# Four-layer convolution and attention kernel: attention weights turned inside the layer's own block, a second pair of banks for some row maxima, another order in the S5 layer, and pre-added norm sums in the last layer

## What was changed

- Attention: the separate block for the weights is gone. x is loaded first, then the weights into space of `heads` and `probs`, which the layer uses only later; the weights are turned and split in the layer's own block, between the steps of the first group norm, over 8 PSUM banks instead of 4. Engines no longer wait for the fills at their start. Staging and the loads of heads 0 and 1 are in another order.
- Attention loop: 6 of the 64 row-score tiles of a batch (in heads 1 and 2) go to a second pair of banks, so that their matmuls need not wait for the maximum before.
- S5: the scaling of the second norm is put into the middle of the next input's rotation, ahead of the next statistics; TensorE does the second norm's sums of squares two tiles earlier.
- Last layer: VectorE adds the three tiles of h and of its squares, so each norm sum is one matmul instead of three.

```diff
 N = HEADS * UNITS
 RING, SLOTS, LAG = 4, 4, 2
 PAIRS = HEADS // 2
-ALL_FILLED = 6
+ALL_FILLED = 7
 USED = 2 * HEAD + 16
...
+qkv_rows = heads[:, :, :].rearrange("p a b -> p (a b)")[:, 0:3 * CT * C].rearrange("p (r c) -> p r c", c=C)
+proj_rows = probs[:, :, :].rearrange("p a b -> p (a b)")[:, 0:CT * HEADS * 64].rearrange("p (m h d) -> p m h d", m=CT, d=64)
 inv_row = nc.dram_tensor("inv_row", [2, T], F32).ap()
...
+high_kept = signal("high_kept")
+low_kept = signal("low_kept")
+TURNS = [(t, name) for t in range(CT) for name in ("k", "q", "v")] + [(pair, "proj") for pair in range(PAIRS)]
+SPLITS, BANKS_OF_GROUPS = 3 * CT, 2
+BANKS_OF = [m_psum[:, n, 0:C] for n in range(4)] + [o_psum[:, n, 0:C] for n in range(2)] + [s_psum[:, n, 0:C] for n in range(2)]
+OTHER_PAIR = [(1, 3), (1, 5), (1, 7), (2, 1), (2, 3), (2, 5)]
+def other_pair(g, tile, i):
+    return i is not None and (g - AHEAD, tile) in OTHER_PAIR
+def pair_of(other):
+    return m_psum[:, 2:4, :] if other else m_psum[:, 0:2, :]
...
 sp.dma_start(xin[:, :], whole(slice(0, 1))).then_inc(x_loaded, 16)
+for part in range(3):
+    sp.dma_start(qkv_rows[:, CT * part:CT * (part + 1), :],
+                 w_qkv[C * part:C * (part + 1)].rearrange("(r p) c -> p r c", p=P)).then_inc(w_loaded, 16)
+sp.wait_ge(filled.sem, filled.at(1))
+for m in range(CT):
+    sp.dma_start(proj_rows[:, m, :, 0:HEAD], w_proj.rearrange("(p m) (h d) -> m p h d", m=CT, d=HEAD)[m]).then_inc(w_loaded, 16)
+sp.dma_start(proj_b[:, :], b_proj.rearrange("(p t) -> p t", t=CT)).then_inc(w_loaded, 16)
 sp.wait_ge(filled.sem, filled.at(ALL_FILLED))
 for p in range(EARLY):
     stage(p, 0, None)
-    if p == 3:
+    if p == 5:
         load_head(0, None)
+    if p == 7:
         load_head(1, None)
-    if p == 7:
-        sp.wait_ge(head_loaded[0], 80)
-        load_head(2, None)
+sp.wait_ge(head_loaded[0], 80)
+load_head(2, None)
 for g in range(AHEAD):
     place_max(g, None)
...
 def _(pool):
+    pool.memset(proj_rows, 0.0).then_inc(filled.next(), 1)
     for tile, value in ((k_lo[:, :, :], 0.0), (k_hi[:, :, :], 0.0), (q_all[:, :, :], 0.0), (v[:, :, :, HEAD:64], 1.0)):
         pool.memset(as_f32(tile), value).then_inc(filled.next(), 1)
     pool.memset(inv_wide[:, :], 0.0).then_inc(filled.next(), 1)
-    pool.wait_ge(filled.sem, filled.at(5))
+    pool.wait_ge(filled.sem, filled.at(6))
     pool.memset(as_f32(k_lo[32:64, :, :]), 1.0).then_inc(filled.next(), 1)
     assert filled.count == ALL_FILLED
...
 group_rstd(None)
+for n, (part, name) in enumerate(TURNS):
+    act.wait_ge(turned.sem, turned.at(n + 1))
+    target = proj_w[:, part, :] if name == "proj" else weights[name][0][:, part, :]
+    nc.scalar.copy(target, BANKS_OF[n % BANKS]).then_inc(high_kept.next(), 1)
 for p in range(EARLY):
     split(p, 0, None)
...
 dve.sem_inc(*pair_done.lead())
 dve.sem_inc(*o_added.lead())
 dve.sem_inc(*y_made.lead())
-dve.wait_ge(filled.sem, filled.at(ALL_FILLED))
 def measure(n, i):
     if n == 0:
     dve.wait_ge(rows_made.sem, rows_made.at(row(g, tile, i), i))
     if tile == 0 and i is not None:
         dve.wait_ge(max_placed[g % 2], head_total(g - 2, i, 16))
-    nc.vector.tensor_reduce(maxima[:, g % 2, tile:tile + 1], m_psum[:, 0:2, :].rearrange("p a b -> p (a b)"),
+    source = pair_of(other_pair(g, tile, i)).rearrange("p a b -> p (a b)")
+    nc.vector.tensor_reduce(maxima[:, g % 2, tile:tile + 1], source,
                             AX.X, ALU.max, negate=True).then_inc(rows_max.next(), 1)
...
     split_low(t, None)
+for n, (t, name) in enumerate(TURNS[:SPLITS]):
+    high, low = weights[name]
+    dve.wait_ge(high_kept.sem, high_kept.at(n + 1))
+    nc.vector.tensor_tensor(low[:, t, :], BANKS_OF[n % BANKS], as_f32(high[:, t, :]), ALU.subtract).then_inc(low_kept.next(), 1)
 for p in range(8):
     split(p, 0, None)
 for tile in range(KEYS):
     row_max(0, tile, None)
-    if tile in (2, 5):
-        split(8 + (tile == 5), 0, None)
+    if tile in (1, 3):
+        split(8 + (tile == 3), 0, None)
 for tile in range(KEYS):
     row_max(1, tile, None)
...
 pe.sem_inc(*weighed.lead())
-pe.wait_ge(filled.sem, filled.at(ALL_FILLED))
+def turn(n):
+    part, name = TURNS[n]
+    if n == 0:
+        pe.wait_ge(w_loaded, 16 * 7)
+    if n == BANKS_OF_GROUPS:
+        pe.wait_ge(gn_var.sem, gn_var.at(1))
+    if n >= BANKS:
+        pe.wait_ge(high_kept.sem, high_kept.at(n - BANKS + 1))
+        pe.wait_ge(low_kept.sem, low_kept.at(n - BANKS + 1))
+    for m in range(CT):
+        if name == "proj":
+            source = proj_rows[:, m, 2 * part:2 * part + 2, :].rearrange("p a b -> p (a b)")
+        else:
+            source = qkv_rows[:, CT * ("q", "k", "v").index(name) + m, part::CT]
+        ins = nc.tensor.transpose(BANKS_OF[n % BANKS][:, m * P:(m + 1) * P], source, const["ident"])
+    ins.then_inc(turned.next(), 1)
 def groups(i):
...
         pe.wait_ge(xn_ready.sem, xn_ready.at(CT, i))
-        pe.wait_ge(gn_var.sem, gn_var.at(1, i))
+        pe.wait_ge(rows_max.sem, rows_max.at(row(OTHER_PAIR[-1][0] + AHEAD, OTHER_PAIR[-1][1], i), i))
 elif p >= 2:
     pe.wait_ge(qk_low.sem, qk_low.at(p - 1))
...
     pe.wait_ge(head_loaded[g % 2], head_total(g, i, 80))
-if i is not None or tile > 0 or g > 0:
-    pe.wait_ge(rows_max.sem, rows_max.at(row(g, tile, i) - 1, i))
+place, other = (g - AHEAD, tile), other_pair(g, tile, i)
+if other and place == OTHER_PAIR[0]:
+    pe.wait_ge(qk_low.sem, qk_low.at(piece(PIECES - 1, 0, i), i))
+    pe.wait_ge(gn_var.sem, gn_var.at(1, i))
+elif other:
+    before = OTHER_PAIR[OTHER_PAIR.index(place) - 1]
+    pe.wait_ge(rows_max.sem, rows_max.at(row(before[0] + AHEAD, before[1], i), i))
+elif i is not None or tile > 0 or g > 0:
+    behind = 2 if i is not None and ((place[0], tile - 1) if tile > 0 else (place[0] - 1, KEYS - 1)) in OTHER_PAIR else 1
+    pe.wait_ge(rows_max.sem, rows_max.at(row(g, tile, i) - behind, i))
 for half in range(2):
-    ins = nc.tensor.matmul(m_psum[:, half, :], q_all[:, g % SLOTS, tile::KEYS],
+    ins = nc.tensor.matmul(pair_of(other)[:, half, :], q_all[:, g % SLOTS, tile::KEYS],
                            k_hi[:, g % SLOTS, cols_of(half)], start=True, stop=True)
 ins.then_inc(rows_made.next(), 1)
...
 groups(None)
+for n in range(len(TURNS)):
+    turn(n)
 pe.wait_ge(xn_ready.sem, xn_ready.at(CT))
-pe.wait_ge(gn_var.sem, gn_var.at(1))
+pe.wait_ge(low_kept.sem, low_kept.at(SPLITS))
+pe.wait_ge(high_kept.sem, high_kept.at(len(TURNS)))
+pe.wait_ge(filled.sem, filled.at(ALL_FILLED))
 for p in range(8):
     for t in range(CT):
         project_qk(p, 0, t, None)
 for tile in range(KEYS):
     row_scores(0, tile, None)
-    if tile in (2, 5):
+    if tile in (1, 3):
         for t in range(CT):
-            project_qk(8 + (tile == 5), 0, t, None)
+            project_qk(8 + (tile == 3), 0, t, None)
 pe.wait_ge(qk_low.sem, qk_low.at(EARLY))
...
 nc.vector.tensor_tensor(more[1], re, sin[0], ALU.mult).then_inc(turned_in.next(), 1)
 dve.wait_ge(turned_in.sem, turned_in.at(base + 2, i))
 nc.vector.tensor_tensor(to[0], to[0], more[0], ALU.add).then_inc(turned_in.next(), 1)
+if between is not None:
+    between()
 dve.wait_ge(u_product.sem, u_product.at(TILES * half + 4, i))
 nc.vector.tensor_tensor(to[2], one, cos[1], ALU.mult).then_inc(turned_in.next(), 1)
...
     centre(norm1, f1[i % 2], averaged1, centred1, i + 2)
+scale_second = (lambda: scale(norm2, y, inv_made2, scaled2, i)) if here else None
 if after:
-    turn_in(i + 1, 1)
+    turn_in(i + 1, 1, scale_second)
+elif here:
+    scale_second()
+if third:
+    scale(norm1, f1[i % 2], inv_made1, scaled1, i + 2)
 if batch(i + 3):
     moments(i + 3)
-if here:
-    scale(norm2, y, inv_made2, scaled2, i)
-if third:
-    scale(norm1, f1[i % 2], inv_made1, scaled1, i + 2)
 if after:
     scan(i + 1, 0)
...
     fill_b(i + 1, 0, 2, TILES)
+    fill_b(i + 1, 1, 0, 1)
 if third:
     sums(norm1, norm_psums[0], hid[:, 0, :], summed_x1, averaged1, i + 2)
 if after:
-    fill_b(i + 1, 1, 0, TILES)
+    fill_b(i + 1, 1, 1, 2)
 if here:
     sums(norm2, norm_psums[1], z[:, 0, :], summed_sq2, varied2, i)
+if after:
+    fill_b(i + 1, 1, 2, TILES)
 if third:
     sums(norm1, norm_psums[0], hid[:, 0, :], summed_sq1, varied1, i + 2)
...
+def add_tiles(tile, half, first, summed):
+    at = half_of(v[:, 0, :], half)
+    nc.vector.tensor_tensor(at, first, half_of(tile[:, 1, :], half), ALU.add).then_inc(summed.next(), 1)
+    dve.wait_ge(summed.sem, summed.now(i))
+    nc.vector.tensor_tensor(at, at, half_of(tile[:, 2, :], half), ALU.add).then_inc(summed.next(), 1)
 maximum(0)
 gap(0)
...
         nc.vector.scalar_tensor_tensor(at, gates[n], 0.5, at, ALU.mult, ALU.mult).then_inc(h_made.next(), 1)
+    dve.wait_ge(h_made.sem, h_made.at(ITEMS + CT * (half + 1), i))
+    add_tiles(h, half, half_of(h[:, 0, :], half), h_summed)
 sum_side(1, 3)
 mix(0, i)
 for half in range(2):
     dve.wait_ge(averaged.sem, averaged.at(half + 1, i))
     norm.vector_centre(h, half).then_inc(centred.next(), 1)
 add_side(1)
+for half in range(2):
```

(19 more changed lines are left out.)

## The program it belongs to

```python
# layer 0: attention, 8 heads of 48
qkv = einsum('oc,bchw->bohw', w_qkv, x)
att = softmax(q * d**-0.5 @ k.T); out = att @ v
out = einsum('oc,bchw->bohw', w_proj, out) + b_proj
# layer 1: S5
fx = layernorm(u); Bu = B_bar @ fx; xs = scan(lam_bar, Bu)
y = gelu(2*real(Cc @ xs) + D*fx) + fx
fy = layernorm(y); z = fy @ W_enc.T
y = (z1 * gelu(z2)) @ W_dec.T + fy
# layer 2: depthwise 7x7, 5x3, 3x5 and separable convolutions
# layer 3: RWKV and a 3x3 convolution
h = r * (wkv_scan(k, v) + flip(wkv_scan(flip(k), flip(v)))) * 0.5
mu = mean(h, -1); var = mean((h - mu)**2, -1)
hn = (h - mu) * rsqrt(var + 1e-05) * ln_g + ln_b
y = leaky(bn(conv3x3(x)));  out = (hn @ Wo.T) * gamma_g + y * gamma_s
```

## Where the time went without the edit

| what | value |
|---|---|
| time, median of 3 runs | 4696.08 us (4695.15 to 4696.87) |
| profiled execution, its own time and its span | 4696.8 us, 4695.2 us |
| PE, DVE, ACT, POOL busy | 90%, 66%, 49%, 29% of the span |
| attention's start, 0 to 137 us | PE busy 66.8 us |
| attention's loop, 137 to 2190 us | PE 1892.4, DVE 1385.6, ACT 1336.5 us |
| last layer, 3400 to 4695 us | PE 1275.7, DVE 990.5, ACT 613.1 us |
| granted TensorE clock: 0 to 57.7, 137 to 2190, 3400 to 4695 us | 0.75, 0.97, 1.00 |
| S5's VectorE add of a half tile (z<-z,y, 128x512) | mean 692 ns |
| S5's TensorE fill of the next input's second half (24 matmul records) | 10.46 us |

### Profiler output for the unedited kernel

The page is one execution under the profiler, slowest core; times in us unless marked ns, Lnnn a source line. Parts: engine busy times, 40 slices in busy tenths (PEclk is TensorE's granted clock), DMA queues, the critical chain, the costliest instruction groups (busy, mean ns, idle before and its releaser), DMA issues. The chain is left out here.

```text
span 4695.2 us, 47829 instructions
## 1 busy us (share of the span) xinstructions
PE 4220.4 (90%) x13579; PEld 2587.8 (55%) x13579; DVE 3099.2 (66%) x3176; ACT 2286.7 (49%) x3613; POOL 1339.5 (29%) x993
## 2 busy tenths in 40 slices
PE   4999999999999999578999994895699999999999
PEld 3777777777777768333444441785344444444444
DVE  3767575757676767567776663243678778768777
ACT  1767686868585858333322221211345445444543
POOL 1657585757584857120000001110000000000000
PEclk7999999999999999779999997998799999999999
DMA  3233333333333323211111012234200110110110
GB/s 104 71 93 93 92 108 95 91 91 92 95 93 89 96 81 102 87 40 41 41 41 41 37 44 79 61 103 145 83 5 35 40 40 0 40 40 0 40 40 13
DMA packets 116311, 308.02 MB, mean 66 GB/s; under 512 B 47056, under 2 KB 48720, under 8 KB 106528
## 3 DMA queue, kind: packets, MB, share of 16 engines
q1 hardware_dynamic: 110848, 294.50, 20.0%
q0 software_dynamic: 3840, 11.01, 1.0%
q10 hardware_dynamic: 1440, 0.16, 0.0%
HBM read 198.24 MB, written 106.85 MB: 65 GB/s over the span
## 5 line engine op out<-in xcount | busy, mean ns | idle before, releaser
L491 POOL TENSOR_TENSOR probs_lo<-probs,probs_hi 128x512 fp32r<-128x512 f32 x848 | 1170.4, 1394 | 680.0 <-ACT probs L533 658.4
L593 DVE TENSOR_REDUCE maxima<-m_psum 128x1 fp32r<-128x1024 f32 x528 | 645.4, 1222 | 376.4 <-PE m_psum L733 375.5
L532 ACT ACTIVATE probs_hi<-s_psum 128x512 fp32r<-128x512 f32 x1024 | 613.3, 599 | 402.7 <-PE o_psum L762 240.0
L2292 PE MATMUL psum<-mixes,conv_t 128*128 128x512 f32 x1728 | 751.2, 593 | 0.0
L533 ACT ACTIVATE probs<-s_psum 128x512 f32<-128x512 f32 x1024 | 608.9, 595 | 0.0
L2292 PEld LDWEIGHTS psum<-mixes,conv_t 128*128 128x128 f32 x1728 | 327.8, 190 | 409.5 <-issue 409.5
L746 PE MATMUL s_psum<-q_all,k_hi 128*128 128x512 f32 x1026 | 428.4, 418 | 15.5 <-ACT probs L533 15.2
L762 PE MATMUL o_psum<-probs_lo,v 128*112 128x512 f32 x1024 | 410.6, 401 | 4.4 <-DVE probs_lo L669 3.9
L733 PE MATMUL m_psum<-k_hi,q_all 128*128 128x512 f32 x1056 | 361.1, 424 | 56.0 <-DVE maxima L593 45.1
L747 PE MATMUL s_psum<-q_all,k_lo 128*128 128x512 f32 x1026 | 406.3, 396 | 0.0
L757 PE MATMUL o_psum<-probs_hi,v 128*112 128x512 f32 x1024 | 405.6, 396 | 0.0
(11 more groups left out here) (308 smaller groups left out, 6576.5 us busy)
## 6 DMA issues: line engine op xcount, KB each, us to landing
xin<-in_x SPq DMA_DIRECT2D x17, 1536.0 KB, 7.3
xin<-x SPq DMA_DIRECT2D x17, 1536.0 KB, 6.9
k_hi<-k_rows_hi SPq DMA_DIRECT2D x134, 192.0 KB, 3.4
xres<-x SPq DMA_DIRECT2D x16, 1536.0 KB, 7.2
xb<-x SPq DMA_DIRECT2D x4, 4096.0 KB, 16.6
k_rows_hi<-stage_hi SPq DMA_DIRECT2D x54, 256.0 KB, 2.1
k_rows_lo<-stage_lo SPq DMA_DIRECT2D x54, 256.0 KB, 2.3
q_rows_hi<-stage_hi SPq DMA_DIRECT2D x52, 256.0 KB, 2.1
```

The costliest lines, as they stand in the source:

```text
L491: pool.tensor_tensor(probs_lo[:, u % RING, :], probs[:, u % RING, :], as_f32(probs_hi[:, u % RING, :]), ALU.subtract).then_inc(pool_low.ne ...
L532: nc.scalar.activation(probs_hi[:, u % RING, :], s_psum[:, u % 2, :], ACT.Exp, scale=SCALE)
L593: nc.vector.tensor_reduce(maxima[:, g % 2, tile:tile + 1], m_psum[:, 0:2, :].rearrange("p a b -> p (a b)"), AX.X, ALU.max, negate=True).th ...
L2292: ins = nc.tensor.matmul(bank, conv_w[:, t, down, factor, m * P:(m + 1) * P], mixes[:, factor, t, down:down + S, :].rearrange("p a b -> p ...
```

## Expected

TensorE was taken to set the loops' time (90% busy) and a serial chain the start. Start 28, attention loop 18, S5 28 and last layer 50 sum to 124 us less: 4572 us, between 4545 and 4602.

## On the chip

Run time went down by 2.4%.

The changed kernel takes 4582.15 us (median of 4 runs, 4581.92 to 4584.95); the kernel before took 4695.61 us beside it. The ratio is 0.976 with a 95% interval of 0.9743 to 0.9776: 113.5 us less. The profiled execution has a span of 4580.3 us against 4695.2, 114.9 us less.

A forecast was written before the change was run, and what follows sets the result against it.

The forecast's parts named there:

- Last layer: forecast 50: Last layer: a third of the norm-sum matmuls left, 56.7 of TensorE's 85.0 us go, less 6 us for VectorE's adds: 50 us.
- 6 us for VectorE's eight adds a batch: Last layer: eight adds of about 0.69 us, 5.5 us a batch, mostly hidden in VectorE's 40.7 us wait; 6 us taken off.
- Start: forecast 28: Kernel start: x first, no wait for fills, projection near 33 us instead of 57.7, 24 us less; head order 4 more.
- The 4 us for the better order of the head loads: Kernel start: heads loaded in a better order give some 4 us beyond the 24 us from the earlier projection.
- Attention loop: forecast 18: Attention loop: TensorE waits 28 us for row maxima; the second pair of banks covers heads 1 and 2, counted 18 us.
- S5: forecast 28: S5 layer: of TensorE's 52.5 us wait for scaled y before the encoder, about 28 us come back through earlier squares and scaling.
- The other side: Last layer and S5: adds fall into the h-to-projection chain, S5 lists wait on each other; gains eaten, about 4705 us.

## Afterwards

### Why the prediction was right, and which terms were off

The forecast was 4572 us, 4545 to 4602, faster with 0.97; measured were 4582.15 us against 4695.61, 113.5 us less where 124 were forecast. The time came within the range. Two of the four terms were too large, by 17 us together, and the other two too small, by 6, so part of the errors cancelled.

**Main cause.** The kernel is faster because TensorE, which sets the loops, lost work, waits and falls of its clock, and because the serial start lost two things that stood in its way, the separate block for the weights and the wait for Pool's fills. Put back one at a time, the four parts cost: the last layer's norm sums 54.9 us (4637.02), the attention's start 28.8 us (4610.94), S5's orders 16.0 us (4598.19), the second pair of banks 12.8 us (4594.92); together 112.5 of 113.5 us, each known to some 3 us only, as the start of one and the same code varies by that much.

**Last layer: forecast 50, measured 54.9.** The mechanism was right: one matmul for three, on an engine that was busy nearly all the time there. The norm sums' busy time went from 85.0 to 30.1 us, and all of these 54.9 us reached the end. The term was mis-sized where I took off 6 us for VectorE's eight adds a batch. They cost nothing: with the adds kept and the norm matmuls done three times over, the kernel took 4636.25 us, against 4637.02 with neither the adds nor the saving. VectorE had waited 40.7 us for the sums' means and 55.6 us for the scale factors, and the adds filled that. Little of this reserve is left: those waits are now 0.0 and 1.3 us. The gain is 54.9 and not two thirds of 85.0, which is 56.7, because the matmuls that stayed cost 30.1 us, 1.8 more than a third.

**Start: forecast 28, measured 28.8 (30.4 to the loop's begin in the traces).** The step from "x is asked for at 26.8 us and the statistics wait for Pool's fills until 42.6" to a first projection near 33 us was right: it is at 32.6. The 4 us for the better order of the head loads came as 5.3 between the first projection and the loop, where one wait of TensorE of 9.0 us for a row maximum went; the order alone was not put back. One thing in the chain I had not seen: the scaling of x took 5.00 us in place of 2.26, as it now runs beside a fill. It was made up by x landing at 9.95 us, where I had said about 12. Pool's fill runs from 17.04 to 20.54 us, and one of the three scalings, which began at 17.53, took 3.558 us where the other two took 0.8. The Trainium skill (SBUF — State Buffer, section "Who interferes with whom") says that VectorE, in some modes of such instructions, and GpSimd (Pool) need the same pair of ports, which one instruction holds to its end. By that rule the scaling waits out the fill and then takes its own 0.8 us, to 21.3 us; the trace agrees, as it ended at 21.1.

**Attention loop: forecast 18, measured 12.8.** The step that failed was to count the waits for a row maximum that go as time gained. They did go: between the changed kernel with its row scores in one pair of banks and the changed kernel itself, from 28.9 to 9.6 us. But TensorE then came earlier to its other partners: its waits for exponentials and for the low parts of VectorE and Pool rose from 19.5 to 34.9 us. Named waits alone leave 3.9 us. The larger part is one that I had not counted at all: the clock. With one pair it fell to 1.2 GHz for about 3.4 us once in every batch, 8 times in the loop, and in the changed kernel 3 times; at 1.7 us each that is 8.5 us, and TensorE's busy time in the loop fell from 1729.6 to 1719.3 us for the same matmuls. So the forecast was near because two things that it left out, 15.4 us of new waits and 8.5 us of clock, went opposite ways: that is luck. A gap of less than 1 us between 12.8 and these sums lies within the scatter. Which waits make the clock fall stays open: with two pairs TensorE still waits 2.32 us in one piece once in every batch, and only 3 of these 8 waits have a fall at their end.

**S5: forecast 28, measured 16.0.** The step that failed: with the sums of squares half a fill earlier and the scaling no longer behind the statistics, about 28 us of TensorE's 52.5 us of waits for the scaled y before the encoder were to come back, at no price elsewhere. The wait fell to 30.3 us, so 22.2 came back, and the layer's setup took 3.8. Three things stood against the forecast. First, ScalarE's list: y's affine stands behind the other norm, whose sum waits for Pool's adds, so 4.08 us are left in each of six batches where it had been 7.36 in five and 4.69 in one. Second, the scaling moved to where Pool adds squares, and both became slower: 2.5 to 2.8 us a half for 1.75, and 2.66 us for an add of 1.27. Over the layer the scaling of y costs VectorE 10.9 us more (27.4 to 38.3). Third, the first statistics now come after the scaling, and TensorE's group sums wait for them ahead of the first fill; the layer's setup is 3.8 us longer, and with the old orders put back it was 80.0 us again. Behind ScalarE's list VectorE's is next: with ScalarE's affine of y put ahead of the other norm's logarithms and exponentials, 24.5 us of waits for y went and 19.3 us of waits for the first gate product came, and the kernel took 4580.35 us, no less within its scatter. That VectorE's statistics cause this second wait is read from the timeline and from the one batch without them; moving them alone was not tried.

**The other side.** The danger named was that VectorE's adds fall into the chain from h to the output projection and the S5 lists make each other wait, up to 4705 us. The first did not happen at all; the second showed as waits inside the S5 layer, but the reordered layer still came out 16.0 us shorter.

### What to carry to other kernels

Work that TensorE does only to add tiles can go to an engine that is waiting for just that result: its busy time then comes back in full, here, where the helper had waited longer than the adds take. The length of a wait is not what its removal gives: ask who the engine meets next (here 19.3 us went and 15.4 came back), and compare its busy time for the same instructions too, with the granted clock beside it, as there most of the gain lay (8.5 of 12.8 us). When a list is reordered, follow each item that moved back (here the statistics) to everyone who waits for it, at the layer's first iteration too, where nothing hides it.

### What the hardware showed that I had not expected

VectorE and Pool slow each other, in both directions. In the S5 layer the scaling of y (two inputs in SBUF) is 27.4 us in all before and 38.3 us after, and one of Pool's three kinds of adds goes from 20.7 to 28.7 us. With the S5 orders alone put back they are 27.4 and 20.6 us, so it is the new place of the scaling, beside Pool's adds, that slows both. One batch of the changed kernel:

```profile
2584.32 1.72 POOL L1179 TENSOR_TENSOR hid<-hid 128x512 f32<-128x512 f32 x1
2585.17 5.23 DVE L862 TENSOR_TENSOR y<-y,ln_inv 128x1536 f32<-128x1536 f32 x2 [0.26 <-ACT ln_inv L858]
2586.12 2.66 POOL L1181 TENSOR_TENSOR hid<-hid 128x512 f32<-128x512 f32 x1
```

The same Pool add takes 1.27 us elsewhere, and half of the scaling 1.75. The rows look like turns, in which each instruction waits for the other engine's to end and then takes about its usual time: the first half of the scaling ends at 2587.66 us, 1.62 behind the end of Pool's first add (2586.04); Pool's second add ends at 2588.78, 1.12 behind that; the second half ends at 2590.40, 1.62 behind that. A fill by Pool, which only writes, held up a scaling of VectorE with one input too, the one of 3.558 us at the start.
